# Three moves in a fused token layer on one core: a fifth early weight split, another engine for each group's last sum, and another load of the first ids

### What is the reference?

```python
h = jnp.take(w, x, axis=0)                        # x: (16, 128), h: (16, 128, 128)
h = h + attn(layernorm(h))
h = h + ffn(layernorm(h))

def attn(x):                                      # per sequence of 128
    Q, K, V = x @ Wq.T, x @ Wk.T, x @ Wv.T        # 64, 64, 128 wide
    dist_sq = maximum(q_sq[:, :, None] + k_sq[:, None, :] - 2.0 * (Q @ K.T), 0.0)
    return softmax(-dist_sq / (2.0 * lam * lam)) @ V

def ffn(x):                                       # 8 experts, hidden width 512
    h = gelu(einsum('nd,edh->neh', x, w1) + b1)
    y = einsum('neh,ehd->ned', h, w2) + b2
    return einsum('ned,ne->nd', y, leaf_probs(x)) # leaf_probs: 8 per token
```

### Which lines change?

- GpSimd's second run of splits before the loop takes tiles 3 and 4 instead of tile 3 alone, so tile 4 is split ahead of the power of the second group's first normalization; in the loop the later tiles each move up by one place. VectorE's `normalize(0, whole(1))` moves from the end of unit 0 to the place ahead of the loop, behind `split(0, 1)`. The high part of tile 13 is rounded four units later.
- The last of the eight sums of each group but the last is made by VectorE (`last_add`), right behind the mix that it needs, instead of by GpSimd. (In the last group VectorE made it already.)
- The ids of the first four sequences are loaded once more, straight in the form that the gather wants (one id per partition and sequence), on SyncE's queue; the load of rows that VectorE turns goes to ScalarE's queue. The first four gathers wait for the new load, the rest for VectorE's turn as before.

```diff
--- before.py
+++ after.py
@@ -50,7 +50,7 @@
     VQ = HD + D
     LN_EPS = 1e-5
     LAM_MIN = 0.001
-    GAP = 184
+    GAP = 176
     ROWS = NODES + E + E * KT
     assert S == P and D == P and N * 4 == 2048 and UPE == 2 and 2 * HD == P
 
@@ -69,6 +69,7 @@
 
         ident = sb("ident", [P, P])
         ids_rows = sb("ids_rows", [32, S], i32)
+        ids_first = sb("ids_first", [P, GB], i32)
         ids_cols = sb("ids_cols", [P, 32], i32)
         h = sb("h", [P, NB, D])
         wkq_rows = sb("wkq_rows", [P, D])
@@ -131,6 +132,7 @@
         pa = [ctx.enter_context(nc.psum_tensor(f"pa{i}", [P, N], f32)) for i in range(2)]
 
         ids_in = sem("ids_in")
+        ids_first_in = sem("ids_first_in")
         ids_turned = sem("ids_turned")
         rows_in = sem("rows_in")
         lambda_in = sem("lambda_in")
@@ -329,7 +331,9 @@
 
         @block.sync
         def _(sp):
-            sp.dma_start(ids_rows[0:NB, :], x).then_inc(ids_in, 16)
+
+            sp.dma_start(ids_first[:, :], x[0:GB, :].rearrange("b s -> s b"),
+                         allow_slow_non_contiguous=True).then_inc(ids_first_in, 16)
             sp.dma_start(wkq_rows[0:HD, :], wk).then_inc(rows_in, 16)
             sp.dma_start(wkq_rows[HD:2 * HD, :], wq).then_inc(rows_in, 16)
             sp.dma_start(wv_rows[:, :], wv).then_inc(rows_in, 16)
@@ -375,9 +379,10 @@
                                     base=0, pattern=[[-1, P]], channel_multiplier=1).then_inc(ident_ready, 1)
 
             def gather(b, done):
+                ids = ids_first if b < GB else ids_cols
                 nc.gpsimd.indirect_dma_start(
                     out=h[:, b, :], out_offset=None, in_=tok_w,
-                    in_offset=bass.IndirectOffsetOnAxis(ap=ids_cols[:, b:b + 1], axis=0)).then_inc(done, 16)
+                    in_offset=bass.IndirectOffsetOnAxis(ap=ids[:, b:b + 1], axis=0)).then_inc(done, 16)
 
             def inverse_deviation(k, c):
                 pool.wait_ge(ln_var[k], c.turn)
@@ -397,16 +402,17 @@
             def add(g, e):
                 pool.wait_ge(mixed, g * E + e + 1)
                 if e > 1:
-                    pool.wait_ge(added, g * (E - 1) + e - 1)
+                    pool.wait_ge(added, g * (E - 2) + e - 1)
                 nc.gpsimd.tensor_tensor(acc[:, :], acc[:, :], part[:, e % 2, :], ALU.add).then_inc(added, 1)
 
-            pool.wait_ge(ids_turned, 1)
+            pool.wait_ge(ids_first_in, 16)
             pool.wait_ge(neg_half_set, 1)
             first, second = HALVES
             for c in HALVES:
                 for b in range(c.b0, c.b0 + c.nb):
                     gather(b, gathered_seq[b])
             inverse_deviation(0, first)
+            pool.wait_ge(ids_turned, 1)
             gather(GB, gathered_group[0])
             inverse_deviation(0, second)
             for b in range(GB + 1, 2 * GB):
@@ -419,11 +425,11 @@
             weights_low((2,))
             inverse_deviation(1, second)
             pool.wait_ge(ln_done[1], second.turn)
-            weights_low((3,))
+            weights_low((3, 4))
             inverse_deviation(0, whole(1))
             pool.wait_ge(ln_done[0], whole(1).turn)
 
-            later_tiles = {0: (4,), 1: (5, 6), 2: (7,), 3: (8,), 4: (9,), 5: (10, 11), 6: (12,), 7: (13, 14), 8: (15,)}
+            later_tiles = {0: (5,), 1: (6, 7), 2: (8,), 3: (9,), 4: (10,), 5: (11,), 6: (12,), 7: (13,), 8: (14,), 9: (15,)}
             gathers = {10: (0, 1), 11: (2,), 12: (3,)}
 
             for g in range(G):
@@ -433,6 +439,7 @@
                         inverse_deviation(1, whole(n))
                     if n + 1 < G and s == 15:
                         inverse_deviation(0, whole(n + 1))
+
                     if s % 2 == 0 and s > 2 and (n < G or s < U - 2):
                         add(g, s // 2 - 1)
                     if g == 0 and s in later_tiles:
@@ -440,11 +447,10 @@
                     if n + 1 < G and s in gathers:
                         for b in gathers[s]:
                             gather((n + 1) * GB + b, gathered_group[n])
-                if n < G:
-                    add(g, E - 1)
 
         @block.scalar
         def _(act):
+            act.dma_start(ids_rows[0:NB, :], x).then_inc(ids_in, 16)
 
             act.dma_start(ids_rows[NB:2 * NB, :], x).then_inc(ids_in, 16)
             act.dma_start(lam[:, 0:1], log_lambda.rearrange("(a n) -> a n", a=1).to_broadcast([P, 1])).then_inc(lambda_in, 16)
@@ -710,7 +716,7 @@
                 if e % 2 == 0:
                     dve.wait_ge(leaf_spread[e // 2], 16 * g + 16)
                 if e > 2:
-                    dve.wait_ge(added, g * (E - 1) + e - 2)
+                    dve.wait_ge(added, g * (E - 2) + e - 2)
                 dst = acc[:, :] if e == 0 else part[:, e % 2, :]
                 dve.scalar_tensor_tensor(out=dst, in0=y[e % 2][:, :], scalar=b2_t(e), in1=leaf_bc[:, e, :],
                                          op0=ALU.add, op1=ALU.mult).then_inc(mixed, 1)
@@ -725,10 +731,10 @@
                                                     op1=ALU.add)
                 last.then_inc(bias_added, 1)
 
-            def last_add():
-                e = E - 2
-                dve.wait_ge(mixed, (G - 1) * E + e + 1)
-                dve.wait_ge(added, G * (E - 1) - 2)
+            def last_add(g):
+                e = E - 1 if g < G - 1 else E - 2
+                dve.wait_ge(mixed, g * E + e + 1)
+                dve.wait_ge(added, g * (E - 2) + e - 1)
                 dve.tensor_tensor(acc[:, :], acc[:, :], part[:, e % 2, :], ALU.add).then_inc(sum_added, 1)
 
             def finish(g):
@@ -791,6 +797,9 @@
             leaves(0)
             first_leaves_turned()
             split(0, 1)
+            normalize(0, whole(1))
+
+            tiles_high = {2: (12,), 6: (13,), 7: (14, 15)}
 
             for g in range(G):
                 n = g + 1
@@ -799,12 +808,11 @@
                     if s == 0 and g > 0:
                         leaves(g)
                         mix(g - 1, E - 1)
+                        last_add(g - 1)
                     if s == 2 and g > 0:
                         finish(g - 1)
-                    if g == 0 and s == 2:
-                        weights_high((12, 13))
-                    if g == 0 and s == 7:
-                        weights_high((14, 15))
+                    if g == 0 and s in tiles_high:
+                        weights_high(tiles_high[s])
                     if s == 3:
                         mix(g, 0)
                     if s % 2 == 0 and s > 2 and s != 10:
@@ -812,7 +820,7 @@
                     if s == 5 and n == G:
                         last_bias()
                     if s == 14 and n == G:
-                        last_add()
+                        last_add(g)
                     if c:
                         if s == 1 and g > 0:
                             normalize(0, c)
@@ -843,8 +851,6 @@
                         split(n, s + 2 - U)
                     if s == 9:
                         mix(g, 4)
-                    if g == 0 and s == 0:
-                        normalize(0, c)
 
 
             g = G - 1
@@ -993,10 +999,8 @@
                 return last
 
             def sum_turn(g):
-                if g < G - 1:
-                    pe.wait_ge(added, (g + 1) * (E - 1))
-                else:
-                    pe.wait_ge(sum_added, 1)
+                pe.wait_ge(sum_added, g + 1)
+                if g == G - 1:
                     pe.wait_ge(out_ready, g)
                 for b in range(GB):
                     last = turn(pa[1][:, b * P:(b + 1) * P], acc[:, b * P:(b + 1) * P], ident[:, :])
```

### What does the profiler show before the change?

One profiled execution on the slowest core, in us unless ns is written; L12 is line 12 of the kernel. 1 busy time (PEld: TensorE's weight loads), 2 busy tenths in 40 slices (PEclk: granted clock), 3 DMA queues, 4 the chain that ended last, 5 costly groups with the idle time before them and its releaser, 6 DMA issues.

```text
span 231.2 us, 3080 instructions
## 1 busy us (share of the span) xinstructions
PE 215.9 (93%) x1045; PEld 176.8 (76%) x1045; DVE 177.5 (77%) x324; ACT 167.3 (72%) x253; POOL 95.6 (41%) x74
## 2 busy tenths in 40 slices
PE   0898868999999998999999998999999999999995
PEld 0776746788868886788888886788888888888885
DVE  3567788789798598667799698767898685899644
ACT  2089895978868776978788776968788778765950
POOL 4756409496958523022248723012245220222220
PEclk9999997999999999999999999999999999999999
DMA  1299337000000002800000004800000004700001
GB/s 34 56 306 373 93 72 296 0 3 0 0 0 23 26 0 78 333 4 1 0 1 23 26 0 140 271 3 0 0 0 1 3 0 169 244 0 3 0 0 45
DMA packets 11438, 15.18 MB, mean 66 GB/s; under 512 B 1360, under 2 KB 8095, under 8 KB 11423
## 3 DMA queue, kind: packets, MB, share of 16 engines
q1 hardware_dynamic: 10446, 13.80, 18.0%
q0 software_dynamic: 512, 1.05, 1.7%
q10 hardware_dynamic: 464, 0.14, 0.2%
HBM read 13.87 MB, written 1.11 MB: 65 GB/s over the span
## 4 chain that ended last, share of the span: by engine, by line
PE 78%; DVE 9%; POOL 6%; ACT 3%; issue 2%; DMA 1%; POOLq 0%; ACTq 0%
PE hid L941 11%; PE hid L946 11%; PE hid L942 11%; PE y L981 11%; PE y L982 10%; PE y L986 10%; DVE g_lo L705 3%; POOL acc L401 2%; POOL h L378 2%; PE pa L890 2%; PE hid L992 2%; PE pa L874 2%; PE y L976 1%; PE pa L899 1%; PE pa L881 1%
## 5 line engine op out<-in xcount | busy, mean ns | idle before, releaser
L515 ACT ACTIVATE g_full<-hid,small_t 128x512 f32<-128x512 f32 x120 | 80.6, 689 | 35.1 <-PE hid L946 31.8
L705 DVE TENSOR_TENSOR g_lo<-g_full,g_hi 128x1024 fp32r<-128x1024 f32 x60 | 81.6, 1361 | 20.1 <-ACT g_hi L525 19.3
L401 POOL TENSOR_TENSOR acc<-acc,part 128x512 f32<-128x512 f32 x26 | 39.6, 1523 | 86.2 <-DVE part L715 86.2
L941 PE MATMUL hid<-x_hi,w_hi 128*128 128x512 f32 (+1 forms) x132 | 53.3, 404 | 3.6 <-POOL w_lo L394 2.8
L946 PE MATMUL hid<-x_lo,w_hi 128*128 128x512 f32 (+1 forms) x132 | 51.0, 390 | 0.0
L942 PE MATMUL hid<-x_hi,w_lo 128*128 128x512 f32 (+1 forms) x132 | 50.9, 386 | 0.0
L981 PE MATMUL y<-g_hi,w_hi 128*128 128x512 f32 x120 | 48.8, 407 | 0.0
L982 PE MATMUL y<-g_hi,w_lo 128*128 128x512 f32 x120 | 46.9, 391 | 0.0
L525 ACT ACTIVATE g_hi<-g_full 128x1024 fp32r<-128x1024 f32 x39 | 41.3, 1060 | 1.1
L986 PE MATMUL y<-g_lo,w_hi 128*128 128x512 f32 x120 | 37.1, 391 | 0.0
L941 PEld LDWEIGHTS hid<-x_hi,w_hi 128*128 128x128 f32 x132 | 25.0, 189 | 9.4 <-POOL w_lo L394 3.2
(11 more groups left out here) (120 smaller groups left out, 209.3 us busy)
## 6 DMA issues: line engine op xcount, KB each, us to landing
leaf_bc<-leaf_scratch SPq DMA_DIRECT2D x16, 512.0 KB, 5.6
w_raw<-in_L_ffn_w_dram SPq DMA_DIRECT2D x16, 256.0 KB, 6.2
out_dram<-h SPq DMA_DIRECT2D x3, 256.0 KB, 6.7
h<-in_L_tok_w_dram,ids_cols POOLq DMA_INDIRECT x16, 3.1
out_dram<-h SPq DMA_DIRECT2D x2, 64.0 KB, 1.5
out_dram<-h ACTq DMA_DIRECT2D x2, 64.0 KB, 1.6
wv_rows<-in_L_attn_Wv_dram SPq DMA_DIRECT2D x1, 64.0 KB
b_bc<-in_L_ffn_b_dram SPq DMA_DIRECT2D x1, 64.0 KB, 6.5
```

Of the source, the lines that this page charges most:

```text
L401: nc.gpsimd.tensor_tensor(acc[:, :], acc[:, :], part[:, e % 2, :], ALU.add).then_inc(added, 1)
L515: last = nc.scalar.activation(to[:, t * N:(t + 1) * N], hid[u % 2][:, t * N:(t + 1) * N], ACT.Gelu, bias=b1_t(e, kp * UT + t))
L705: dve.tensor_tensor(g_lo[:, u % HS, :], g_full[:, u % 2, :], g_hi[:, u % HS, :].bitcast(f32), ALU.subtract).then_inc(g_lo_done, 1)
L941: mm(dst, w_hi, x_hi[:, toks], start=True, stop=False)
```

### How long did it take before?

| what | value |
|---|---|
| time, median of 3 runs (lowest to highest) | 233.21 us (231.6 to 234.77) |
| time of the profiled execution, and its span | 233.02 us, 231.2 us |
| busy: TensorE, VectorE, ScalarE, GpSimd | 93%, 77%, 72%, 41% |
| TensorE's waits for GpSimd: `w_lo` (L941), `acc` (L1002) | 2.8 us (once), 1.6 us (2 times) |
| TensorE's first wait, for the weight rows of the attention | 5.6 us |
| DMA, issue to landing: ids (16 rows, two loads) | 1.5 and 1.7 us |
| DMA, issue to landing: `lam` (one value to each of 128 partitions) | 2.6 us |
| mean granted clock of TensorE | 0.993 |

### What happened to the run time?

The kernel now needs 2.6% less time.

| | before | after |
|---|---|---|
| median, lowest to highest | 232.41 us (231.6 to 234.77) | 227.4 us (226.99 to 227.49) |
| ratio, with its 95% interval | | 0.9738 (0.9685 to 0.9792) |
| span of the profiled execution | 231.2 us | 225.7 us |
| mean granted clock in it | 0.993 | 1.000 |
| spread of the four runs | 3.2 us | 0.5 us |

A forecast was written before the change was run, and what follows sets the result against it. TensorE, busy 93% of the span, was taken to bound the kernel. The terms 2.8 + 1.5 + 1.6 - 0.8 = 5.1 us gave 228.1 us, with a range of 226.0 to 230.7.

The forecast's parts named there:

- The wait for tile 4: Second group's start: tile 4 split directly after tile 3, ready near 27 us, so TensorE's 2.8 us wait goes in full.
- The low clock behind the gap: After TensorE's wait for tile 4: mean granted clock 0.78 over 7.6 us, priced at 1.7 us, taken as 1.5 us gained.
- VectorE's earlier normalization: Holds back the second unit's low part by about 1.1 us, covered by TensorE's six matmuls of the next up product.
- Two waits of 0.8 us for the sums: At two group changes: VectorE sums in 0.69 us against GpSimd's 2.2, gaining 1.6 us; VectorE's own work hardly grows.
- The scattered load of the first ids: At the start: 512 four-byte pieces land in 3 to 4 us, first gather 0.2 to 1.5 us later; 0.8 us lost.

### Why was the prediction right, and where its terms were off?

The prediction was 228.1 us, and the kernel took 227.4 us. The main cause is what it named first: GpSimd no longer splits the fifth weight tile behind a wait for VectorE's normalization, and TensorE no longer stands idle for it. With that part undone alone the kernel took 231.05 us in the median, 3.65 us more; undoing the sums alone cost 1.76 us and undoing the ids alone 0.1 us. The three add up to 5.5 us. The kernel after lies 5.0 us below the median of the kernel before in the first comparison, and 5.6 us below that of its later runs; in runs of the kernel before whose clock never fell (231.4 to 232.0 us) it is 4.0 to 4.6 us.

- *The wait for tile 4 goes, worth 2.8 us.* The wait went in full: TensorE's product starts at 32.95 us instead of 35.71. Its worth was 2.1 us (229.46 us, in the run without this part whose clock never fell, less 227.4). Some comes back as a new wait: TensorE now stands 0.4 us for ScalarE's copy of the turned rows, which it did not with the stall in place. Where the other 0.3 us go is not shown. The term was sized from the wait alone, 0.7 us too high.
- *The low clock behind the gap, worth 1.5 us.* Right in kind, and about right for the likeliest run; but it is a chance and not a constant. With the stall in place the mean granted clock of the whole run was 1.000, 0.993 or 0.985, and the times stood in three steps some 1.5 us apart. In the lowest the profile has TensorE at 0.50, that is 1.2 GHz, from 34.9 to 41.8 us. When the wait was kept but filled with 22 transposes, all six runs had their clock at 0.999 or more, and the median was 229.76 instead of 231.05 us (these six were made on another chip; the kernel before took 233.04 us in the median on that chip and 233.03 on this). So the low clock came from TensorE's idle time and not from the transfers or GpSimd's splits of that stretch. This also explains why the kernel's spread fell from 3.2 to 0.5 us: all four runs of the kernel after have their clock at 1.000. The Trainium skill, TensorE: Matmul & The Clock Gate, section "Part 1: The HAM clock gate", says that the throttled clock is the default and that activity releases it, and lists the two states 1.2 and 2.4 GHz; the stretches at 0.50 and 1.00 agree.
- *VectorE's earlier normalization, which delays a later subtraction of VectorE's by 1.1 us, is covered by TensorE's products.* It is: TensorE does not wait for that subtraction. But it also brings nothing: with it back in its old place the kernel took 227.51 us, and with it early but the tile late TensorE waited 2.6 us, no better to speak of than 2.8. GpSimd then started its split 0.7 us earlier and needed 2.2 instead of 1.3 us for it, beside a subtraction of VectorE that began 0.16 us ahead.
- *Two waits of 0.8 us for the sums go, worth 1.6 us, and VectorE's work hardly grows.* Right: 1.76 us. VectorE pays 0.69 us for its sum at a change of group, and its normalization, which took 2.07 us beside GpSimd's sum of 2.19 us, takes 1.11 us without it. The Trainium skill, SBUF — State Buffer, section "SBUF: two separate sides", says that VectorE and GpSimd share one pair of ports, which one of the two holds for a whole instruction while the other waits, if VectorE's operation reads two SBUF inputs (and GpSimd's reads SBUF) or is in a mode that uses both ports. The long sum agrees with it: it started 0.17 us behind a subtraction of VectorE's with two inputs, and took 2.19 instead of 1.3 us. No run here shows the lock itself, or the mode in which the normalization ran.
- *The scattered load of the first ids (512 pieces of 4 bytes) takes 3 to 4 us and costs 0.8 us at the start.* This step failed. The estimate went up from the 2.6 us of a load with 128 pieces; the 512 pieces landed in 2.2 us, and the first gather came 0.4 us earlier instead of later. But neither did the 0.4 us reach the end: with the ids taken back the kernel took 227.52 us. The profile of the kernel after has the first expert product at 21.40 us, against 21.27 before; TensorE's fills ran slower there and were still under way when the first rows were ready. Six profiles with the new load have this product between 20.84 and 21.72 us, the later the longer the fills ran slow. That the fills are the reason is read from these traces and was not tried alone.

The forecast gain was 5.1 us, and the measured parts are 2.1 + 1.5 + 1.8 + 0.1 = 5.5 us. The two misses, 0.7 us too much gained for the wait and 0.9 us too much lost at the start, nearly cancel. That the sum was closer than its terms was luck.

### What carries over to other kernels?

When TensorE is near its limit, look for one long idle stretch of another engine that ends inside TensorE's wait: the cure was to put ready work (a split) ahead of a wait in an in-order engine, and the move of the awaited work itself brought nothing. Price a stall of TensorE with its wait and with the clock behind it, and take a spread of times in steps, with steps in the granted clock, as the sign of such a stall. An operation moved from GpSimd to VectorE may cost VectorE almost nothing, where the two were slowing each other: here 0.69 us more for the sum and 0.96 us less for the normalization.

### What was not expected of the hardware?

- With a stall of 2.6 to 2.8 us the clock was low for none, some 3.4 or some 6.8 us: the profile of the kernel before has it from 36.1 to 39.5 us, that with the first part undone from 34.9 to 41.8 us, that with only tile 4 late from 35.9 to 39.3 us, and other runs of the same kernels had a mean granted clock of 1.000. It fell 1.9 to 3.2 us after TensorE had stopped, twice only when TensorE was at work again or just about to be. No profile shows a lower clock at the stalls of 0.8 us at the changes of group.
- 512 pieces of 4 bytes landed in 2.2 us, where one piece of 4 bytes to each of 128 partitions took 2.6 us. More pieces did not mean a later landing here; the two loads differ in their queue as well.
- At the start the profile's granted clock reads 1.00, while 15 filling transposes took 2.94 us in one run and 3.46 us in another (0.20 and 0.23 us each), and 22 later ones, with the clock at 1.00 too, 2.56 us (0.12 us each). There the durations show the slower stretch and the granted clock does not.
